# L1 context attention: a quarter of the exponentials made by VectorE and GpSimd, scores three steps ahead

## What was changed

Of every four steps the first (4q) leaves ScalarE. VectorE multiplies its scores by the inverse norms, out of PSUM into a buffer of its own in SBUF (two such buffers), and GpSimd replaces them there by e to that power, with a two-tensor instruction whose first operand is one column that holds e. ScalarE makes the other three. The weighings within four steps are done in the order 4q+1, 4q+2, 4q+3, 4q. TensorE makes the scores three steps ahead of the weighing, where it was two. The new buffers lie where the context chunks 1 and 2 are loaded, so the layout of the chunk buffers changes (slot before part), and of batch 1 only chunk 0 is loaded during the attention of batch 0; chunks 1 and 2 are loaded at the start of the stage that makes its keys and values.

```diff
@@ -6,6 +6,7 @@
 
 
 
+import math
 from contextlib import ExitStack
 
 import numpy as np
@@ -2549,12 +2550,14 @@
 
 C_SLOTS = 3
 C_PARTS_AT = 210912
+C_SLOT_BYTES = 3 * CHUNK * 4
+C_AHEAD = 1
 
 
 def context_part_buffers(core, ctx):
 
     c = Tiles()
-    c.parts = core.nc.alloc_sbuf_tensor_at(core.unused("c1_parts"), [P, 3, C_SLOTS, CHUNK], F32R, offset=C_PARTS_AT)
+    c.parts = core.nc.alloc_sbuf_tensor_at(core.unused("c1_parts"), [P, C_SLOTS, 3, CHUNK], F32R, offset=C_PARTS_AT)
     c.arrived = [[core.sem(ctx, f"c1_arrived{i}_b{b}") for i in range(C_SLOTS)] for b in range(B)]
     return c
 
@@ -2562,7 +2565,7 @@
 def load_context_parts(sp, core, b, c, n):
 
     for i in range(3):
-        sp.dma_start(c.parts[:, i, n % C_SLOTS, :].bitcast(F32),
+        sp.dma_start(c.parts[:, n % C_SLOTS, i, :].bitcast(F32),
                      core.context_parts[b, i, :, n * CHUNK:(n + 1) * CHUNK]).then_inc(c.arrived[b][n % C_SLOTS], 16)
 
 
@@ -2573,7 +2576,7 @@
     nc, psum = core.nc, core.psum
     G = 4
     SLOTS = C_SLOTS
-    cA_hi, cA_lo, cB = (s.c.parts[:, i, :, :] for i in range(3))
+    cA_hi, cA_lo, cB = (s.c.parts[:, :, i, :] for i in range(3))
     arrived = s.c.arrived[b]
     with ExitStack() as ctx:
         sq = core.sbuf(ctx, "k1_squared", [P, 2, CHUNK])
@@ -2604,8 +2607,9 @@
 
             @block.sync
             def _(sp):
-                for c in range(SLOTS, CHUNKS):
-                    sp.wait_ge(v_done, 2 * (c - SLOTS + 1))
+                for c in range(C_AHEAD if b > 0 else SLOTS, CHUNKS):
+                    if c >= SLOTS:
+                        sp.wait_ge(v_done, 2 * (c - SLOTS + 1))
                     load_context_parts(sp, core, b, s.c, c)
                     if c == CHUNKS // 2 + 2:
                         if b == 0:
@@ -2735,6 +2739,27 @@
                          keys[row:row + HD1, g, cols].bitcast(F32)).then_inc(k_ready[half], 16)
 
 
+QUAD = 4
+ORDER_IN_QUAD = (1, 2, 3, 0)
+OTHER = 0
+EULER = math.e
+
+
+def weighing_place(step):
+
+    return step // QUAD * QUAD + ORDER_IN_QUAD.index(step % QUAD)
+
+
+def weighed_step(place):
+
+    return place // QUAD * QUAD + ORDER_IN_QUAD[place % QUAD]
+
+
+def steps_of_scalar(step):
+
+    return step // QUAD * (QUAD - 1) + sum(r != OTHER for r in range(step % QUAD + 1))
+
+
 def l1x_attention(core, b, s, keys, inv_norm, k_ready):
 
     nc, psum = core.nc, core.psum
@@ -2742,10 +2767,17 @@
     STEPS1 = GROUPS * KT
     with ExitStack() as ctx:
         PROB_SLOTS = 3
+        OTHER_SLOTS = 2
         probs = core.sbuf(ctx, "probs1", [P, PROB_SLOTS, GROUP, L])
+        probs_p = core.nc.alloc_sbuf_tensor_at(core.unused("probs1_by_gpsimd"), [P, OTHER_SLOTS, GROUP, L], F32,
+                                               offset=C_PARTS_AT + C_SLOT_BYTES)
+        euler = core.sbuf(ctx, "euler", [P, 1])
         sem = lambda n: core.sem(ctx, n)
         s_done = sem("scores1_done")
         p_ready = sem("probs1_ready")
+        scaled = sem("scores1_scaled")
+        power_ready = sem("probs1_by_gpsimd_ready")
+        euler_set = sem("euler_set")
         pv_done = sem("pv1_done")
         kept = sem("o1_kept")
         with nc.Block() as block:
@@ -2756,24 +2788,51 @@
                         sp.wait_ge(pv_done, (n - 1) * HT)
                     load_key_pairs(sp, s, keys, n // 2, n % 2, k_ready)
                     if n == 1 and b + 1 < B:
-                        for c in range(C_SLOTS):
+                        for c in range(C_AHEAD):
                             load_context_parts(sp, core, b + 1, s.c, c)
 
             @block.vector
             def _(dve):
-                for g in range(GROUPS):
+                def scale(quad):
+                    step, slot = quad * QUAD + OTHER, quad % OTHER_SLOTS
+                    kt, bank = step % KT, 2 + 2 * (step % 3)
+                    dve.wait_ge(s_done, step + 1)
+                    if quad >= OTHER_SLOTS:
+                        dve.wait_ge(pv_done, weighing_place(step - OTHER_SLOTS * QUAD) + 1)
+                    dve.tensor_scalar(probs_p[:, slot, :, :], psum[:, bank:bank + 2, :].rearrange("p t (a q) -> p (t a) q", q=L),
+                                      inv_norm[:, kt:kt + 1], None, ALU.mult).then_inc(scaled, 1)
+
+                def keep(g):
                     dve.wait_ge(pv_done, (g + 1) * KT)
                     dve.tensor_copy(s.o_raw[:, g, b * L:(b + 1) * L], psum[:, g % 2, 0:L]).then_inc(kept, 1)
+
+                for quad in range(STEPS1 // QUAD):
+                    scale(quad)
+                    if quad % (KT // QUAD) == 0 and quad > 0:
+                        keep(quad // (KT // QUAD) - 1)
+                keep(GROUPS - 1)
+
+            @block.gpsimd
+            def _(pool):
+                pool.memset(euler[:, :], EULER).then_inc(euler_set, 1)
+                pool.wait_ge(euler_set, 1)
+                for quad in range(STEPS1 // QUAD):
+                    slot = quad % OTHER_SLOTS
+                    pool.wait_ge(scaled, quad + 1)
+                    pool.tensor_tensor(probs_p[:, slot, :, :], euler[:, 0:1, None].to_broadcast([P, GROUP, L]),
+                                       probs_p[:, slot, :, :], ALU.pow).then_inc(power_ready, 1)
 
             @block.scalar
             def _(act):
                 for step in range(STEPS1):
-                    kt = step % KT
+                    if step % QUAD == OTHER:
+                        continue
+                    kt, slot = step % KT, (steps_of_scalar(step) - 1) % PROB_SLOTS
                     act.wait_ge(s_done, step + 1)
-                    if step >= PROB_SLOTS:
-                        act.wait_ge(pv_done, step - PROB_SLOTS + 1)
+                    if step >= QUAD:
+                        act.wait_ge(pv_done, weighing_place(step - QUAD) + 1)
                     bank = 2 + 2 * (step % 3)
-                    act.activation(probs[:, step % PROB_SLOTS, :, :], psum[:, bank:bank + 2, :].rearrange("p t (a q) -> p (t a) q", q=L),
+                    act.activation(probs[:, slot, :, :], psum[:, bank:bank + 2, :].rearrange("p t (a q) -> p (t a) q", q=L),
                                    ACT.Exp, scale=inv_norm[:, kt:kt + 1]).then_inc(p_ready, 1)
 
             @block.tensor
@@ -2784,7 +2843,10 @@
                     if kt % HT == 0:
                         pe.wait_ge(k_ready[half], (g + 1) * PAIR_COPIES * 16)
                     if step >= 3:
-                        pe.wait_ge(p_ready, step - 2)
+                        if (step - 3) % QUAD == OTHER:
+                            pe.wait_ge(scaled, (step - 3) // QUAD + 1)
+                        else:
+                            pe.wait_ge(p_ready, steps_of_scalar(step - 3))
                     for pair in range(2):
                         for h in range(2):
                             rows = slice(GD * h, GD * (h + 1))
@@ -2794,23 +2856,29 @@
                     last.then_inc(s_done, 1)
 
                 def weigh(step):
-                    g, kt = step // KT, step % KT
-                    pe.wait_ge(p_ready, step + 1)
-                    if kt == 0 and g >= 2:
+                    g, kt, place = step // KT, step % KT, weighing_place(step) % KT
+                    if step % QUAD == OTHER:
+                        pe.wait_ge(power_ready, step // QUAD + 1)
+                        weights = probs_p[:, step // QUAD % OTHER_SLOTS, :, :]
+                    else:
+                        pe.wait_ge(p_ready, steps_of_scalar(step))
+                        weights = probs[:, (steps_of_scalar(step) - 1) % PROB_SLOTS, :, :]
+                    if place == 0 and g >= 2:
                         pe.wait_ge(kept, g - 1)
                     for r in range(GROUP):
                         at = ((g * KT + kt) * GROUP + r) * VW
                         last = pe.matmul(psum[32 * r:32 * r + 32, g % 2, 0:L], s.values_flat[:, at:at + 32],
-                                         probs[:, step % PROB_SLOTS, r % 2 * 2 + r // 2, :], start=kt == 0, stop=kt == KT - 1,
+                                         weights[:, r % 2 * 2 + r // 2, :], start=place == 0, stop=place == KT - 1,
                                          tile_position=(0, 32 * r))
                     last.then_inc(pv_done, 1)
 
                 scores(0)
                 scores(1)
-                for step in range(STEPS1):
-                    if step + 2 < STEPS1:
-                        scores(step + 2)
-                    weigh(step)
+                scores(2)
+                for place in range(STEPS1):
+                    if place + 3 < STEPS1:
+                        scores(place + 3)
+                    weigh(weighed_step(place))
 
 
 def l1x_output(core, s, w_self, w_mixture):
```

## The computation

```python
def _L1_xattn_ref(query, key, value, Wq, bq, Wk, bk, Wv, bv, Wo, bo, ln_gamma, ln_beta):
    QUERY_DIM, KV_DIM, EMBED_DIM, NUM_HEADS = (256, 192, 256, 16)
    SCALE = HEAD_DIM ** (-0.5)
    ...
    Qp = query @ Wq + bq
    K = _l2norm(key @ Wk + bk)
    V = value @ Wv + bv
    Q = _l2norm(Qp)
    ...
    scores = jnp.einsum('bhqd,bhkd->bhqk', Q, K) * SCALE
    attn = jax.nn.softmax(scores, axis=-1)
    out = jnp.einsum('bhqk,bhkd->bhqd', attn, V)
    ...
```

## Where the time went without the edit

| what | value |
|---|---|
| time, median of 3 (lowest to highest) | 1890.29 us (1885.97 to 1895.62) |
| the profiled execution: its own time, its span | 1898.37 us, 1896.6 us |
| mean granted TensorE clock | 0.933 |
| busy over the whole span: PE, DVE, ACT, POOL | 89%, 46%, 62%, 38% |
| attention of batch 0: first weighing to last exponential | 1327 to about 1456 us |
| attention of batch 1 | 1509 to about 1641 us |
| keys and values of batch 1, between them | 1456 to 1509 us |

### Profiler output for the unedited kernel

One profiled execution on the slowest core, in us unless ns is written; L12 is line 12 of the kernel. 1 busy time (PEld: TensorE's weight loads), 2 busy tenths in 40 slices (PEclk: granted clock), 3 DMA queues, 4 the chain that ended last, 5 costly groups with the idle time before them and its releaser, 6 DMA issues. The chain is left out here.

```text
span 1896.6 us, 33201 instructions
## 1 busy us (share of the span) xinstructions
PE 1694.4 (89%) x13424; PEld 1155.7 (61%) x13424; DVE 871.8 (46%) x1360; ACT 1168.5 (62%) x1477; POOL 725.2 (38%) x370
## 2 busy tenths in 40 slices
PE   5889999999899999999999675869999999777795
PEld 2576777777577776767766454448445744454684
DVE  2465556564655646465530444347001600264585
ACT  1247777777677777777762322126999799624484
POOL 2007676675556758676772031012000100110344
PEclk9899999999999999999988787889999899977798
DMA  5460000000303000000030200024762545400494
GB/s 180 124 239 7 7 12 7 18 7 21 92 2 150 7 18 7 7 18 2 1 89 1 67 1 1 20 67 120 148 101 51 126 83 98 129 1 2 164 313 162
DMA packets 95126, 126.42 MB, mean 67 GB/s; under 512 B 22968, under 2 KB 74016, under 8 KB 90880
## 3 DMA queue, kind: packets, MB, share of 16 engines
q1 hardware_dynamic: 91712, 120.66, 23.6%
q0 software_dynamic: 768, 2.10, 0.3%
q10 hardware_dynamic: 2496, 1.54, 0.3%
HBM read 76.79 MB, written 26.48 MB: 54 GB/s over the span
## 5 line engine op out<-in xcount | busy, mean ns | idle before, releaser
L805 POOL TENSOR_TENSOR sums<-sums,probs 128x1024 f32<-128x1024 f32 x224 | 533.1, 2380 | 264.0 <-ACT probs L840 247.3
L918 DVE TENSOR_REDUCE part_max<-psum_banks 128x2 f32<-128x1024 f32 (+1 forms) x256 | 312.6, 1224 | 155.6 <-PE psum_banks L1097 152.1
L840 ACT ACTIVATE probs<-psum_banks 128x1024 f32<-128x1024 f32 x240 | 233.5, 1022 | 71.6 <-PE psum_banks L1129 71.4
L860 ACT ACTIVATE psum_banks<-shift 128x1024 f32<-128x1024 f32 x256 | 258.0, 1032 | 17.0 <-DVE shift L939 11.5
L2776 ACT ACTIVATE probs<-psum_banks,k_inv_norm 128x1024 f32<-128x1024 f32 x256 | 258.1, 1263 | 2.8 <-PE psum_banks L2791 2.7
L1144 PE MATMUL psum_banks<-probs,values 128*64 128x256 f32 x2048 | 251.8, 388 | 0.0
L1129 PE MATMUL psum_banks<-q_hi,keys 64*128 64x256 f32 x2048 | 201.5, 295 | 0.0
L1144 PEld LDWEIGHTS psum_banks<-probs,values 128*64 128x64 f32 x2048 | 137.0, 138 | 85.0 <-issue 27.1
L910 DVE TENSOR_TENSOR keys<-psum_banks,keys 128x512 fp32r<-128x512 f32 x128 | 88.6, 692 | 204.6 <-ACT keys L817 203.9
L1129 PEld LDWEIGHTS psum_banks<-q_hi,keys 64*128 64x128 f32 x2048 | 151.1, 189 | 46.8 <-issue 43.6
L2803 PE MATMUL psum_banks<-probs,values 128*32 128x256 f32 x2048 | 166.6, 398 | 2.8 <-ACT probs L2776 2.8
(11 more groups left out here) (477 smaller groups left out, 2702.9 us busy)
## 6 DMA issues: line engine op xcount, KB each, us to landing
k_pairs<-keys SPq DMA_DIRECT2D x192, 128.0 KB, 4.3
c_parts<-ctx_parts SPq DMA_DIRECT2D x48, 256.0 KB, 3.9
w_gate_up<-in_L_ffn_gate_proj_w SPq DMA_DIRECT2D x15, 512.0 KB, 4.9
w_gate_up<-in_L_ffn_up_proj_w SPq DMA_DIRECT2D x15, 512.0 KB, 6.1
w_down<-in_L_ffn_down_proj_w SPq DMA_DIRECT2D x15, 512.0 KB, 7.4
wk_pair<-wkv_parts SPq DMA_DIRECT2D x16, 256.0 KB, 3.0
wv_quad<-wkv_parts SPq DMA_DIRECT2D x8, 512.0 KB, 3.9
ctx_parts<-cA_hi SPq DMA_DIRECT2D x2, 2048.0 KB, 11.5
```

The source lines that it names most:

```text
L805: pool.tensor_tensor(sums[:, :, :, :], probs[:, 0, :, :, :] if step == 1 else sums[:, :, :, :], probs[:, step % SLOTS, :, :, :], ALU.add). ...
L840: act.activation(probs[:, step % SLOTS, :, :, :], scores, ACT.Exp, scale=SCALE0).then_inc(p_ready, 1)
L860: act.activation(psum[:, bank:bank + 2, :].rearrange("p h (k q) -> p h k q", q=L), shift[:, m % 2, :, None, :].to_broadcast([P, 2, 2, L]), ...
L918: dve.tensor_reduce(part_max[:, :, i, c], psum[:, bank:bank + 2, 0:width], AX, ALU.max).then_inc(m_read, 1)
```

## Measured

| | before | after |
|---|---|---|
| time, median of 3 | 1890.29 us | 12078.44 us (12076.2 to 12078.51) |
| ratio, with its 95% interval | | 6.39 (6.37 to 6.41) |
| span of the profiled execution | 1896.6 us | 12074.1 us |
| mean granted clock of TensorE | 0.933 | 0.568 |

The change made the kernel slower by 10188 us. The page after: busy us and share of the span of each engine, then rows of its 40 slices. In the attention GpSimd is idle for 4.0 us in all, before its first power in each batch, and all others are nearly always idle.

A forecast was written before the change was run, and what follows sets the result against it. The prediction took TensorE, at 1.00 us a step, as the limit before and GpSimd's power after: 64 x (7.14 - 4.01) = 200 us added, less a gain of 2, gives 2088 us, range 1885 to 2700.

The forecast's parts named there:

- TensorE is at its own limit of 1.00 us a step: Attention stage: a step costs TensorE about 1.00 us however quick the other engines are, though ScalarE's 1.008 us looks like the limit.
- the gain is at most 2 us: Attention, 256 steps: relieving ScalarE of a quarter of its work gains at most 256 x 0.008 us, 2 us.
- two idle times of the same 0.41 us: TensorE's score weight loads: idle 0.41 us before each of two, 1.00 us apart, one put down to issue, one to ScalarE.
- VectorE's scaling takes about 1.22 us and hides: VectorE's added pass over 1024 columns out of PSUM: about 1.22 us, once in four steps, hidden.
- The power hides if it takes less than 4.01 us: GpSimd's power must fit into four steps of TensorE, 4.01 us; otherwise GpSimd sets the pace.
- three plain passes, 7.14 us: GpSimd's power, priced by no row: estimated at three times its plain pass, so 64 powers add 200 us.
- the plain sum of 2.38 us: GpSimd's plainest pass over two such tiles, 2.38 us, taken as the unit for pricing the power.
- the top of the range, seven plain passes: Upper end of the predicted time, 2700 us: a GpSimd power of 16.7 us.
- The direction (0.59 for slower): Whole kernel: chances given were faster 0.05, same 0.36, slower 0.59.
- 1.7 plain passes: GpSimd's power hides below 1.7 times the plain pass, held for the less likely case.
- TensorE at its lower clock level hides behind the power: Attention: four steps at TensorE's lower clock, 4 x 1.73 = 6.9 us, would hide behind a power of 7.14 us.
- Loading the chunks later costs a few us at most: Context chunks 1 and 2, loaded later: a few us at most.

## Afterwards

### Why the prediction was wrong

The main cause of the measured outcome: the power itself. A power costs GpSimd 163.2 us for a tile of 128x1024, and the round of four steps that it has to fit into takes TensorE 4.01 us. 64 powers, one after the other with 4.0 us of idle time in all, are 10444.3 us; less the 256.6 us in which TensorE had done the same rounds before, that gives 10187.7 us, and the kernel got slower by 10188 us. With a product in place of the power, all else unchanged, it took 1887.16 us beside 1888.08 us of the kernel before.

Point by point:

- **TensorE is at its own limit of 1.00 us a step, so the gain is at most 2 us: the limit is right, and nothing contradicts the 2 us.** It was read from two idle times of the same 0.41 us, one put down to ScalarE and one to nothing but issue. Shown by halving ScalarE's exponentials in the kernel before: 0.69 us each, ScalarE idle for 0.31 us of each step, scores still every 1.00 us, and a ratio of 0.9991 (0.9973 to 1.001). The product in place of the power, with ScalarE at three tiles of four, gave 1.001 (0.9987 to 1.0032). In the kernel before, TensorE's matmuls sat idle for only 2.7 and 2.8 us in the whole attention. So the change had nothing to win that these runs can see (at most 5 us by the wider of the two intervals), even with a power that hides.
- **VectorE's scaling takes about 1.22 us and hides: right.** It took 1.28 us, and with the product in place of the power TensorE's matmuls waited for it for 1.3 us in the whole stage, and its weight loads for 1.9 us.
- **The power hides if it takes less than 4.01 us, and beyond that every round gets as long as the power: right.** Three lengths bear it out: 1.89 us (a product) hides; 20.7 us (the power of 128 columns) makes 2960 us, where 1888 + 64 x (20.71 - 4.01) gives 2957; 163.2 us (the power of all 1024 columns) makes 12078 us.
- **The power takes three plain passes, 7.14 us, as an estimate: this is the step that failed, the one term of the sum that no row priced.** The power took 163.2 us, 69 times the plain sum of 2.38 us and 23 times the estimate. The forecast of 2088 us was 198 us slower than the kernel before; the change was 10188 us slower. Even the top of the range, seven plain passes, was short by a factor of ten. The plain sum shows what reading two tiles and writing one costs GpSimd, not what computing costs; it isn't even a lower bound here, as the product with one broadcast column took 1.89 us. The rows of GpSimd before held sums, differences, products and fills, and no power, so nothing bounded it from above, and a range that ended at seven passes claimed knowledge that no row gave. The direction (0.59 for slower) came out, but by luck in part: it rested on the unpriced guess that a power, taken as a logarithm and an exponential for each element, costs more than 1.7 plain passes.
- **TensorE at its lower clock level hides behind the power: right.** Its granted clock was 0.51 over the wait of one round, a step took it 1.74 us when it resumed, and GpSimd had no gap between powers.
- **Loading the chunks later costs a few us at most: it fits.** With order, lead, buffers and loads changed alone the kernel took 1.0021 times the time of before (1.0004 to 1.0039), 1 to 7 us; the waits for the chunks in the traces (1.5 and 2.2 us with the later loads, 1.2 and 2.8 us without) don't show that the loads are the cause.

By the Trainium skill, page "GPSIMD Engine Reference", section 3.1, a two-input elementwise loop of GpSimd is bound by its reads, at about 2.6 cycles of 1.2 GHz for each element of a partition, while loops with three or more operations for each element are bound by instruction slots. An estimate from that page's figure is 2.2 us for 1024 columns of a plain two-input operation. The trace agrees for the sum of two tiles (2.38 us); the product with a broadcast column took 1.89 us, less than this floor, and there the measurement decides. For the power the runs show 0.159 us a column, which at the clock of that page would be about 190 cycles, an estimate: by it, reads are not what bounds a power.

What inside the instruction takes this time is open; the profile shows it as one block, and no run shows that it is made of a logarithm and an exponential. The time didn't vary with the data of these 64 tiles (163203 to 163261 ns), but all of them had e as the base and, by the reference's normalised keys and queries and its factor of 1/4, exponents between -0.25 and 0.25. It isn't a large fixed part: by the two sizes that is 0.36 us. A power whose first operand is a full tile was not run.

### What to carry to other kernels

Before work moves to an engine, price the operation there, not the engine: one instruction of the new operation in any kernel would have shown 163 us against a budget of 4.01 us. Where no row prices it, a plain operation on the same tile says little about it, and the range has to stay open upwards. And before an engine is relieved, see whether the one that seems to wait for it would be any quicker: an idle time of the same length under two releasers (0.41 us, ScalarE or issue) is a sign that it would not, and halving ScalarE's work, with the pace still 1.00 us, showed it.

### What the runs showed of the hardware that was not expected

- GpSimd's two-tensor power in fp32: 163.2 us for 128x1024, 20.7 us for 128x128, so 0.159 us a column and 0.36 us fixed by these two sizes, and for the large one the same within 58 ns over 64 tiles. Its first operand was a broadcast column. A product of the same operands: 1.89 us.
- That product, whose first operand is one broadcast column, took 1.89 us, where the sum of two full tiles takes 2.38 us.
- TensorE waited 157 us of a round and was at 1.2 GHz when it resumed (1.74 us a step). This cost nothing, as GpSimd alone set the pace.
